# Graph network: in the last spline, six of a block's 32 tiles get their node rows from TensorE instead of GpSimd

### What does this kernel compute?

```python
new_pseudo = jnp.clip(pseudo + t[col] - t[row], 0.0, 1.0)
basis2, idx2 = spline_basis(new_pseudo)     # 8 corners of a 5x5x5 grid
return spline_conv(x, row, col, basis2, idx2, conv_w, conv_b)

def spline_conv(x, row, col, basis, idx, W, b):
    z = jnp.einsum('ni,kio->nko', x, W).reshape(N * K, Fout)
    gathered = z[col[:, None] * K + idx]
    msg = jnp.einsum('es,eso->eo', basis, gathered)
    out = jax.ops.segment_sum(msg, row, num_segments=N)
    deg = jax.ops.segment_sum(jnp.ones_like(msg[:, 0]), row, num_segments=N)
    return out / jnp.maximum(deg, 1.0)[:, None] + b
```

### What was edited?

For the last six tiles of each block the rows no longer come from an indirect DMA. The node table (25 by 128 rows) is loaded on chip once and split into three bf16 parts whose sum is the f32 value. A node number is split into a low digit (512 values) and a high digit (7 values). VectorE makes a one-hot of the low digit (128 edges x 512, bf16), TensorE transposes it in four pieces, ScalarE copies them back from PSUM, and TensorE multiplies them with the table: 4 x 3 matmuls of 7 x 35 = 245 columns for a tile, summed in PSUM. VectorE multiplies by the one-hot of the high digit and reduces over it, into `far`. This goes by pairs of tiles, three pairs a block, for the block two ahead of the outer products. GpSimd gathers the other 26 tiles. Two small PSUM tensors share a bank to make room.

```diff
+class PickedRows:
+    LOW, HIGH, PAIRS = 4, 7, 3
+    TILES = 2 * PAIRS
...
+    def one_hots(self, dve, m, pairs, first=False):
+        for j in pairs:
+            if not first:
+                dve.wait_ge(self.turned, (m - 1) * self.PAIRS + (j + 1))
+            for u in range(2):
+                last = self.nc.vector.tensor_scalar(self.hot[j][:, u, :, :].rearrange("p l e -> p (l e)"), self.iota[:],
+                                                    self.digit[:, bass.ds(m * self.TILES + (2 * j + u), 1)], None, ALU.is_equal)
+            last.then_inc(self.hots, 1)
+    def keep_own(self, dve, ch, m, j, far):
+        nc, shape = self.nc, [P, 2, self.HIGH, self.width]
+        own = self.own[:, bass.ds(m * self.TILES + 2 * j, 2), :].unsqueeze(3).to_broadcast(shape)
+        dve.wait_ge(self.picked, m * self.PAIRS + (j + 1))
+        nc.vector.tensor_mul(self.kept[:], self.ps_pick[j % 2][:], own).then_inc(self.kept_sem, 1)
+        dve.wait_ge(self.kept_sem, m * self.PAIRS + (j + 1))
+        at = TB - self.TILES + 2 * j
+        ch.step(nc.vector.tensor_reduce(far[:, at:at + 2, :], self.kept[:].rearrange("p u a f -> p u f a"), AX.X, ALU.add))
+    def turn(self, pe, m, j, first=False):
+        pe.wait_ge(self.hots, m * self.PAIRS + (j + 1))
+        if not first or j >= 1:
+            pe.wait_ge(self.copied, m * self.PAIRS + j)
+        for u in range(2):
+            for k in range(self.LOW):
+                last = self.nc.tensor.transpose(self.ps_turn[:, u, k, :], self.hot[j][:, u, k, :], self.g.ident_bf[:])
+        last.then_inc(self.turned, 1)
+    def pick(self, pe, m, j, first=False):
+        pe.wait_ge(self.copied, m * self.PAIRS + (j + 1))
+        if not first or j >= 2:
+            pe.wait_ge(self.kept_sem, m * self.PAIRS + (self.before(j) + 1))
+        for u in range(2):
+            to = self.ps_pick[j % 2][:, u, :, :].rearrange("p a f -> p (a f)")
+            for k in range(self.LOW):
+                for part in range(3):
+                    last = self.nc.tensor.matmul(to, self.turned_hot[j][:, u, k, :], self.parts[:, k, part, :, :].rearrange("p a f -> p (a f)"),
+                                                 start=(k == 0 and part == 0), stop=(k == self.LOW - 1 and part == 2))
+        last.then_inc(self.picked, 1)
+    def copy(self, act, m, j, first=False):
+        act.wait_ge(self.turned, m * self.PAIRS + (j + 1))
+        if not first:
+            act.wait_ge(self.picked, (m - 1) * self.PAIRS + (j + 1))
+        self.nc.scalar.copy(self.turned_hot[j][:], self.ps_turn[:]).then_inc(self.copied, 1)
...
-                    for t in range(TB):
+                    for t in range(sl.gathers):
...
                 sl.begin_vector(dve, ch)
+                picks.begin_vector(dve, ch)
+                for m in range(2):
+                    picks.one_hots(dve, m, pairs, first=(m == 0))
+                    for j in pairs:
+                        picks.keep_own(dve, ch, m, j, sl.far[m])
+                picks.one_hots(dve, 2, pairs)
...
+                def following(n, b, turn, scanned=True, keep=True, hots=True):
+                    sl.points(dve, ch, n, b, turn, first=not scanned)
                     sl.spread(dve, n, b, first)
-                    sl.scan(dve, ch, n - 1)
-                    sl.spread(dve, n, b, rest_of)
+                    if scanned:
+                        sl.scan(dve, ch, n - 1)
+                    if keep:
+                        for j in pairs[:-1]:
+                            picks.keep_own(dve, ch, n + 1, j, sl.far[(b + 1) % R])
+                    if hots:
+                        picks.one_hots(dve, n + 2, pairs)
+                    sl.spread(dve, n, b, middle)
+                    if keep:
+                        picks.keep_own(dve, ch, n + 1, pairs[-1], sl.far[(b + 1) % R])
+                    sl.spread(dve, n, b, last)
...
+                def step(n, nxt, turn, ahead=True):
                     sl.outer_products(pe, n)
+                    if ahead:
+                        picks.turn(pe, n + 2, 0)
                     if nxt is not None:
                         sl.near_shifts(pe, n + 1, nxt, turn)
                     sl.through_weights(pe, n)
+                    if ahead:
+                        for j in pairs[:-1]:
+                            picks.turn(pe, n + 2, j + 1)
+                            picks.pick(pe, n + 2, j)
                     sl.turn(pe, n)
+                    if ahead:
+                        picks.pick(pe, n + 2, pairs[-1])
...
+                with act.Fori(0, o.blocks - 2) as n:
+                    sl.copy_products(act, n)
+                    for j in pairs:
+                        picks.copy(act, n + 2, j)
+                    sl.store_rows(act, n)
```

More of the change, by code:

```diff
@@ L1212, with __init__ @@
 class Spline:
-    def __init__(self, nc, c, g, name, fin, fout, sums, near=None, shared=None):
+    def __init__(self, nc, c, g, name, fin, fout, sums, near=None, shared=None, gathers=TB):
         o = g.R
         self.nc, self.g, self.o, self.fin, self.fout, self.sums = nc, g, o, fin, fout, sums
-        self.near, self.shared = near, shared
+        self.near, self.shared, self.gathers = near, shared, gathers
         self.C8, self.V = o.per_tile, o.vb
@@ L1281, in banks @@
                              for k, t in enumerate(range(0, TB, self.bank))]
[L1282 to L1285, removed]
+        if self.near is None:
+            self.ps_out = ps("ps_out", [self.M, self.V])
+            self.ps_by_chunk = ps("ps_by_chunk", [P, self.parts, self.fout])
+        else:
+            rest, by_chunk = ps("ps_rest", [P, 512]), self.parts * self.fout
+            self.ps_out = ps("ps_out", [self.M, self.V])
+            self.ps_by_chunk = rest[:, 0:by_chunk].rearrange("p (q o) -> p q o", o=self.fout)
+            self.ps_shift = rest[:, by_chunk:by_chunk + TB * 3].rearrange("p (t d) -> p t d", d=3)
     def begin_sync(self, sp, weights):
@@ L1331, in points @@
             dve.wait_ge(self.shifts, m + 1)
-            dve.wait_ge(self.gathered[b], turn * (16 * TB) + 16 * TB)
+            dve.wait_ge(self.gathered[b], turn * (16 * self.gathers) + 16 * self.gathers)
             ch.step(nc.vector.tensor_add(self.pos[:], pseudo, far[:, :, self.fin:self.fin + 3]))
@@ L1521, in end_scalar, with __init__, before, load @@
         act.wait_ge(self.keep_in, 16 * self.o.blocks + 16)
+class PickedRows:
+    LOW, HIGH, PAIRS = 4, 7, 3
+    TILES = 2 * PAIRS
+    def __init__(self, nc, c, g, name, width, table):
+        o = g.R
+        self.nc, self.g, self.o, self.width, self.table = nc, g, o, width, table
+        sb = lambda nm, shape, dt=F32: c.enter_context(nc.sbuf_tensor(f"{name}_{nm}", shape, dt))
+        sem = lambda nm: new_sem(nc, c, f"{name}_{nm}")
+        L, H, T, B = self.LOW, self.HIGH, self.TILES, o.blocks
+        self.rows = sb("rows", [P, NB, width])
+        self.parts = sb("parts", [P, L, 3, H, width], BF16)
+        self.rec = sb("rec", [P, B, T, o.words], I32)
+        self.digit_i, self.digit = sb("digit_i", [P, B, T], I32), sb("digit", [P, B * T])
+        self.high, self.own = sb("high", [P, B * T]), sb("own", [P, B * T, H])
+        self.iota = sb("iota", [P, L * P], BF16)
+        self.hot = [sb(f"hot{j}", [P, 2, L, P], BF16) for j in range(self.PAIRS)]
+        self.turned_hot = [sb(f"turned_hot{j}", [P, 2, L, P], BF16) for j in range(self.PAIRS)]
+        self.kept = sb("kept", [P, 2, H, width])
+        self.ps_turn = c.enter_context(nc.psum_tensor(f"{name}_ps_turn", [P, 2, L, P], BF16))
+        self.ps_pick = [c.enter_context(nc.psum_tensor(f"{name}_ps_pick{k}", [P, 2, H, width], F32)) for k in range(2)]
+        self.rows_in, self.rec_in, self.split = sem("rows_in"), sem("rec_in"), sem("split")
+        self.hots, self.turned, self.copied, self.picked, self.kept_sem = (
+            sem(n) for n in ("hots", "turned", "copied", "picked", "kept"))
+    def before(self, j):
+        return j - 2 if j >= 2 else max(k for k in range(self.PAIRS) if k % 2 == j) - self.PAIRS
+    def load(self, sp):
+        o = self.o
+        sp.dma_start(self.rows[:], node_rows(self.table)).then_inc(self.rows_in, 16)
+        sp.dma_start(self.rec[:], o.rec.rearrange("(p n t) w -> p n t w", p=P, t=TB)[:, :, TB - self.TILES:TB, :]).then_inc(self.rec_in, 16)
+    def begin_vector(self, dve, ch):
+        nc, L, H = self.nc, self.LOW, self.HIGH
+        for k in range(L):
+            ch.put(nc.vector.tensor_scalar(self.iota[:, k * P:(k + 1) * P], self.g.iota_row[:], float(k * P - L * P // 2), None, ALU.add))
+        ch.put(nc.vector.memset(self.parts[:, :, :, H - 1, :], 0.0))
+        dve.wait_ge(self.rec_in, 16)
+        ids, flat = self.rec[:, :, :, 0], "p n t -> p (n t)"
+        ch.step(nc.vector.tensor_scalar(self.digit_i[:], ids, L * P - 1, None, ALU.bitwise_and))
+        ch.step(nc.vector.tensor_scalar(self.digit[:], self.digit_i[:].rearrange(flat), float(-(L * P // 2)), None, ALU.add))
```

(68 more changed lines are left out.)

### Where does the old version spend its time?

One profiled execution on the slowest core, in us unless ns is written; L12 is line 12 of the kernel. 1 busy time (PEld: TensorE's weight loads), 2 busy tenths in 40 slices (PEclk: granted clock), 3 DMA queues, 4 the chain that ended last, 5 costly groups with the idle time before them and its releaser, 6 DMA issues. The chain is left out here.

```text
span 9289.9 us, 97773 instructions
## 1 busy us (share of the span) xinstructions
PE 5234.6 (56%) x31067; PEld 3574.3 (38%) x31067; DVE 4224.1 (45%) x11210; ACT 1707.4 (18%) x3033; POOL 4213.3 (45%) x4319
## 2 busy tenths in 40 slices
PE   4333335663666666666662557888882444444444
PEld 4333334552444444443441324444441333333333
DVE  6445454795444444444442115555652333333334
ACT  0111113583222222322230000000000111111111
POOL 3565662103444444444425225555544555555553
PEclk9999998896777777777785778989985666666666
DMA  3122110232111111111115451111101000000000
GB/s 64 62 62 67 56 62 20 84 159 87 33 30 32 34 35 30 31 35 34 31 43 139 169 190 29 28 28 29 30 23 21 13 14 14 14 14 14 14 14 13
DMA packets 388373, 441.47 MB, mean 48 GB/s; under 512 B 241123, under 2 KB 312240, under 8 KB 387901
## 3 DMA queue, kind: packets, MB, share of 16 engines
q1 hardware_dynamic: 194073, 289.05, 9.6%
q0 software_dynamic: 137696, 130.26, 7.2%
q10 hardware_dynamic: 56528, 21.19, 1.1%
HBM read 358.39 MB, written 82.34 MB: 47 GB/s over the span
## 5 line engine op out<-in xcount | busy, mean ns | idle before, releaser
L967 POOL DMA_INDIRECT at_far<-att_table,at_rec x1184 | 1165.1, 984 | 1828.8 <-DVE p_spread L1394 1067.6
L1555 POOL DMA_INDIRECT p_far<-table,p_rec x1184 | 1146.6, 968 | 1096.7 <-DMA p_shift<-shift_chunk 746.5
L1466 PE MATMUL at_bank<-p_outer,p_w 125*64 125x256 f32 x4736 | 1019.4, 474 | 736.4 <-issue 719.3
L2330 PE MATMUL g_l_ps_sum<-g_l_row,g_l_of 128*128 128x392 f32 x3224 | 1172.4, 520 | 241.5 <-issue 191.3
L1453 PE MATMUL p_ps_outer<-p_spread,p_basis 128*125 128x256 f32 x2368 | 794.4, 503 | 787.6 <-issue 324.7
L2252 POOL DMA_INDIRECT g_l_got<-table,g_l_index x806 | 783.5, 972 | 575.2 <-DVE g_l_index L2260 318.4
L550 POOL DMA_INDIRECT rec_r<-so_r_rec,so_r_place x806 | 790.7, 981 | 503.7 <-DVE so_r_rec L468 267.7
L1466 PEld LDWEIGHTS at_bank<-p_outer,p_w 125*64 125x64 f32 x4736 | 504.1, 166 | 1239.7 <-issue 1140.8
L1453 PEld LDWEIGHTS p_ps_outer<-p_spread,p_basis 128*125 128x125 f32 x2368 | 570.0, 252 | 999.8 <-issue 635.9
L1394 DVE TENSOR_TENSOR p_spread<-p_far,mask_r 128x256 f32<-128x256 f32 x1184 | 419.8, 420 | 1160.3 <-remote 806.8
L2330 PEld LDWEIGHTS g_l_ps_sum<-g_l_row,g_l_of 128*128 128x128 f32 x3224 | 642.1, 200 | 772.3 <-issue 320.3
(11 more groups left out here) (475 smaller groups left out, 5792.1 us busy)
## 6 DMA issues: line engine op xcount, KB each, us to landing
adjacent<-ad_by_chunk SPq DMA_DIRECT2D x74, 800.0 KB, 3.3
so_r_row<-pad_src SPq DMA_DIRECT2D x62, 832.0 KB
g_l_counts<-adjacent SPq DMA_DIRECT2D x60, 800.0 KB
g_l1d_counts<-adjacent SPq DMA_DIRECT2D x59, 800.0 KB
so_r_low<-pad_lo_src SPq DMA_DIRECT2D x62, 416.0 KB
at_far<-att_table,at_rec POOLq DMA_INDIRECT x1184
p_far<-table,p_rec POOLq DMA_INDIRECT x1184
rec_r<-so_r_rec,so_r_place POOLq DMA_INDIRECT x806
```

Of the source, the lines that this page charges most:

```text
L967: pool.indirect_dma_start(out=far[b][:, t, :], out_offset=None, in_=g.att_table[:, :], in_offset=bass.IndirectOffsetOnAxis(ap=rec[b][:, t, ...
L1466: last = self.nc.tensor.matmul(to, self.w[:, f, :], self.outer[:, f, :], start=(f < self.G), stop=(f >= self.J - self.G))
L1555: pool.indirect_dma_start(out=sl.far[b][:, t, :], out_offset=None, in_=table[:, :], in_offset=bass.IndirectOffsetOnAxis(ap=sl.rec[b][:, t, ...
L2330: last = nc.tensor.matmul(ps_sum[k][:], of4[b][:, j, :, :].rearrange("p k f -> p (k f)"), row1[b][:, j, k * COLS:(k + 1) * COLS], start=Fa ...
```

### How fast was the old version?

| | before |
|---|---|
| median of 3 runs | 9292.83 us |
| the profiled execution's own time | 9292.12 us |
| its span in the profile | 9289.9 us |
| PE busy | 5234.6 us (56%) |
| VectorE busy | 4224.1 us (45%) |
| GpSimd busy | 4213.3 us (45%) |
| ScalarE busy | 1707.4 us (18%) |
| gathers of the last spline (L1555) | 1184 of 968 ns, 7032.2 to 9156.3 us |
| mean granted TensorE clock | 0.79 of full speed |

### What happened to the run time?

Change in run time: +0.92%.

| | before | changed |
|---|---|---|
| median of 8 runs each | 9301.45 us (9282.07 to 9311.33) | 9382.32 us (9370.18 to 9404.10) |
| ratio, 95% interval | | 1.0092 (1.0080 to 1.0104) |
| the profiled execution's own time | 9292.12 us | 9398.87 us |
| its span | 9289.9 us | 9396.9 us |
| us a block, from one `points` to the next, mean of 34 | 58.8 | 61.1 |

The kernel became slower by 0.92%. The profiled executions lie 107 us apart, 26 more than the medians: the changed kernel's is one of its longest. In the traces 34 x 2.3 = 79 us come from the steady blocks, 19 from the start of the stage and 4 from the last block.

A forecast was written before the change was run, and what follows sets the result against it. Gathers were taken to bind not by length but by delaying PE's signals to other engines. Blocks falling from 59 to about 53 us save 216 us over 36 blocks, less about 40: 9293 - 175, about 9120 us, range 8970 to 9340.

The forecast's parts named there:

- GpSimd's time isn't the bound, but its gathers slow the rest: Last spline: GpSimd idles 18.58 us a block, yet 40.4 us of gathers cost a block 27.4 us through late PE signals.
- gathers 32.8, late signals 3, outer products 15, rest of picks and load 2: Last spline's steady block after the change: these terms in us, about 53 instead of 59.
- Late signals 3: Steady block of the last spline: 3 us for the last late signals after 32.8 us of gathers.
- what is left of picks and load 2: Steady block of the last spline: 2 us for the remaining picks and the load.
- a pick's matmul at 0.15 to 0.25 us: PE in each block: 72 added matmuls of 245 columns and 24 transposes, 14 to 20 us a block at this price.
- 12 of the picks' 14 to 20 us hide where TensorE waits for VectorE: PE in each block: about 12 us of the added work falls where PE waited for VectorE's points anyway.
- VectorE's part of them, put at 6 us: VectorE in each block: six one-hots and three multiply-reduce pairs, estimated at 6 us, largely beside PE.
- The way to the other side: Six late PE signals a block, picks ahead of outer products: 40.6 + 22.3 = 62.9 us, about 9430 us; slower by over 0.2%: 0.24.
- prologue and tail give back 40 us: Start and end of the last spline: being longer, they take about 40 us off the 216 us gained over 36 blocks.

### Why was the prediction wrong?

**The main cause.** The picks (TensorE's transposes and matmuls that take the place of six gathers) stand in TensorE's queue ahead of the outer products, and run just while GpSimd gathers, when TensorE's instructions come slowly and its signals arrive late. So TensorE reaches the outer products on average 11.1 us after the gathers have ended, where the kernel before had reached them 24.4 us ahead of that end, and the block takes 61.1 us instead of 58.8. Two things keep TensorE there: 48 matmuls, each up to 2.8 us after the one before, and two round trips of a transpose, ScalarE's copy and the next step. Either alone still holds it past the gathers' end. With one matmul a tile instead of twelve a block took 58.1 us (the outer products 5.9 us after that end), with one transposed pair instead of three 59.0 (8.8 us after), with both cuts 53.6 (10.3 us ahead). Alone they gain 3.0 and 2.1 us, together 7.5, of the 8.5 us that the picks cost; in the whole kernel's time 1.76 and 0.68% of the kernel before, together 3.15%.

**That GpSimd's time isn't the bound, but its gathers slow the rest: right.** The kernel before with 26 gathers and nothing in their place took 52.6 us a block and 0.972 (0.9704 to 0.9737) of the time before, 6.2 us a block for 7.6 us of gathers. With all picks and a single gather a block took 37.0 us; the other 25 gathers add 24.1 us to it.

**That a block becomes gathers 32.8, late signals 3, outer products 15, rest of picks and load 2, so 53 us: the step that failed.** The gathers were right (32.9 us). The rest was 28.2 us, not 20: 11.1 us from the gathers' end to the first outer product, 13.6 from there to VectorE's last spread, and 3.5 for the load. "Late signals 3" and "what is left of picks and load 2", together 5, were thus mis-sized: they measured 14.6. In a block whose gathers end at 8325.93, the first outer product starts at 8339.65: 4.0 us pass until the first late signal arrives, and 9.7 with picks that were left over. The prediction priced a pick's matmul at 0.15 to 0.25 us, from a matmul of another stage that lasts 267 ns. It took that for one at a low clock, but the granted clock there was 0.90 to 0.97 of full speed; and the length of one record isn't the pace, as records overlap: the picks' matmuls last 310 ns with one gather a block, yet 24 of them take 2.74 us, 0.11 us each. Beside gathers the pace was 0.7 to 2.8 us. The blind spot was to let TensorE's own work in the gathers' time at its plain price, after having read that its signals come late just there.

**That 12 of the picks' 14 to 20 us hide where TensorE waits for VectorE: wrong beside gathers, nearly right without.** With one gather a block the picks add 5.4 us to 31.6, beside 26 gathers 8.5 to 52.6. VectorE's part of them, put at 6 us, took 6.8 (1.67 for the one-hots, three times 0.67 and 1.03 for multiplying and reducing); it wasn't what cost, as with both cuts all of it stayed and a block took 53.6 us.

**The way to the other side was close to what happened.** It named the added signals, late by 4 to 5 us each, and the picks ahead of the outer products, at 62.9 us a block and 9430 us; the trace of the changed kernel shows 61.1, and it took 9382.32. Its terms were a block without gathers of 40.6 us, where 37.0 was measured with one gather, and 22.3 us for the gathers, where 25 of them added 24.1; the two errors partly cancel. The signals of the transposes were late by much more: in the changed kernel the copy of the second pair started on average 20.0 us after its last transpose. But the late signals are only a part of it: with one pair transposed, going from twelve matmuls a tile to one brought a block from 59.0 to 53.6 us at the same signals. The way had no term for the slow matmuls.

**That prologue and tail give back 40 us: 19 and 4 in the trace.** In the prologue the gathers of three blocks run without a pause, and the picks of two blocks go through them. The trace of the changed kernel has the slowest pace there:

```profile
7054.44 3.74 PE L1634 MATMUL p_pick_ps_pick<-p_pick_parts,p_pick_turned_hot 128*128 128x245 bf16 x24
...
7099.25 0.36 PE L1634 MATMUL p_pick_ps_pick<-p_pick_parts,p_pick_turned_hot 128*128 128x245 bf16 x1 [2.44 <-issue]
7102.05 0.36 PE L1634 MATMUL p_pick_ps_pick<-p_pick_parts,p_pick_turned_hot 128*128 128x245 bf16 x1 [2.44 <-issue]
...
7125.94 0.67 DVE L1607 TENSOR_TENSOR p_pick_kept<-p_pick_ps_pick,p_pick_own 128x490 f32<-128x490 f32 x1 [62.82 <-remote]
```

19 us after the first gather TensorE still does 24 matmuls in 3.74 us; 65 us after it, one takes 2.8 us, and VectorE waits 62.82 us.

**What stays open.** How much of the last 1.0 us a block is due to late signals isn't shown: even with both cuts, one round trip over ScalarE and the one over VectorE (pick, multiply, next pick into the same PSUM tensor) remain. No run tells whether the picks would pay in another place of TensorE's order, for instance between the outer products, where no gather runs; that wasn't tried.

### What carries over to other kernels?

Before work is moved to an engine that looks idle, read what the engine's idle time is: if its signals arrive late there, work that is put there can be slow as well, and so can each round trip (a signal of it came 20 us late on average here). Price the new work by rows of the same kind from that very stretch, and look at what stands behind it in the queue. Where taking one cost away brings little, take the second away too before calling either harmless: here two costs covered each other, 3.0 and 2.1 us a block alone and 7.5 together.

### What did the runs show of the hardware?

- While GpSimd issues indirect DMAs (one each 1.25 us), TensorE's pace is set by the instruction. In the steady blocks of the changed kernel a pick's matmul with its load comes on average 0.7 us after the one before from 10 to 20 us after the first gather, and 1.4 us from 25 us on; with 35 columns instead of 245 it is 0.8 and 1.7. After 65 us of gathers without a pause it is 2.8. With one gather a block, and otherwise the same picks, 24 pairs took 2.74 us, 0.11 each.
- The slow pace doesn't set in at once. At the start of a gather stretch 64 matmuls through the weights took 3.85 us. In the prologue TensorE had nothing to do for the first 15 us of gathers, and 19 us after the first gather it still did 24 matmuls in 3.74 us. So the time since the gathers began doesn't set the pace by itself.
- A signal of TensorE reached ScalarE late beside gathers: on average 20.0 us after the records of a pair's transposes end in the changed kernel, at most 32. For the first pair, transposed ahead of the gathers, it was 0.1 us. The Trainium skill, "Perfetto Trace Analysis", section "Tensor Engine Instruction (MATMUL, LD_WEIGHTS)", says that the profiler estimates a matmul's end and that the semaphore's update lies outside the window shown. The trace agrees: with one matmul a tile a transpose's row ends at 8310.4, and the copy that waits for it starts at 8332.36.
- VectorE's operations kept their durations beside gathers: eight spreads took 2.77 us at 8346.53, without gathers, and at 8367.30, beside them. The gathers kept theirs beside the picks (968 ns before, 971 after).
- What slows TensorE isn't settled. The Trainium skill, "NOTIFIC — the notification-queue block", section "7.1 Overflow: three behaviours, one of which stalls the engine", says that the block to which engines send their trace records can stall an engine when a queue is full, where it is set to do so. No run here tells whether it is that or the gathers' descriptors, and a kernel with GpSimd as busy but without DMAs wasn't run.
